# Perceiver kernel: values of the memory attention turned by VectorE and DMAs instead of TensorE

**Profiler page.** The page is one execution under the profiler, slowest core; times in us unless marked ns, Lnnn a source line. Parts: engine busy times, 40 slices in busy tenths (PEclk is TensorE's granted clock), DMA queues, the critical chain, the costliest instruction groups (busy, mean ns, idle before and its releaser), DMA issues. The chain is left out here.

```text
span 2136.0 us, 35519 instructions
## 1 busy us (share of the span) xinstructions
PE 2058.3 (96%) x14806; PEld 1499.0 (70%) x14806; DVE 1230.1 (58%) x2118; ACT 888.0 (42%) x2081; POOL 60.9 (3%) x78
## 2 busy tenths in 40 slices
PE   7999997999999999989999999999999999989999
PEld 6864454688868888744448887778778777775687
DVE  6446687653438888999996112443443534447563
ACT  4233532442333333689993332322322322333342
POOL 0000000000000000200000000000000000000122
PEclk9999998999999999999999999999999999999999
DMA  6300000112010111200021355211311311233001
GB/s 258 106 21 0 2 2 2 60 60 79 20 46 20 60 60 40 99 20 20 1 79 60 101 138 158 82 54 46 91 46 46 91 46 47 69 120 97 1 0 40
DMA packets 80223, 127.59 MB, mean 60 GB/s; under 512 B 7216, under 2 KB 40496, under 8 KB 79600
## 3 DMA queue, kind: packets, MB, share of 16 engines
q1 hardware_dynamic: 80064, 125.32, 18.5%
HBM read 110.23 MB, written 15.07 MB: 59 GB/s over the span
## 5 line engine op out<-in xcount | busy, mean ns | idle before, releaser
L1272 ACT ACTIVATE R<-bank 128x512 f32<-128x512 f32 (+3 forms) x151 | 89.2, 597 | 407.9 <-PE bank L945 325.5
L1538 ACT ACTIVATE R<-R 128x64 f32<-128x64 f32 x896 | 217.0, 342 | 3.3 <-DVE R L2241 3.3
L945 PE MATMUL bank<-cth,wmh 128*128 128x512 f32 x512 | 207.8, 406 | 9.3 <-ACT arena L1643 7.8
L945 PE MATMUL bank<-cth,wml 128*128 128x512 f32 x512 | 202.1, 395 | 0.0
L945 PE MATMUL bank<-ctl,wmh 128*128 128x512 f32 x512 | 201.9, 394 | 0.0
L522 PE MATMUL bank<-XN,arena 128*128 128x512 f32 x320 | 147.2, 612 | 0.0
L945 PEld LDWEIGHTS bank<-cth,wmh 128*128 128x128 f32 x512 | 96.1, 188 | 38.3 <-issue 17.3
L522 PE MATMUL bank<-Y,arena 128*128 128x512 f32 x256 | 115.9, 597 | 1.6 <-ACT H L1581 1.6
L2352 DVE COPY Y<-bank 128x512 f32<-128x512 f32 x128 | 79.2, 681 | 60.5 <-PE bank L994 60.5
L945 PEld LDWEIGHTS bank<-cth,wml 128*128 128x128 f32 x512 | 96.1, 188 | 22.3
L522 PEld LDWEIGHTS bank<-XN,arena 128*128 128x128 f32 x320 | 60.9, 196 | 71.1 <-issue 70.7
(11 more groups left out here) (432 smaller groups left out, 4311.2 us busy)
## 6 DMA issues: line engine op xcount, KB each, us to landing
H<-in_ctxT SPq DMA_DIRECT2D x30, 512.0 KB, 5.1
arena<-in_L_attn_mlp_w SPq DMA_DIRECT2D x8, 1024.0 KB, 5.3
R<-value_rows SPq DMA_DIRECT2D x32, 132.0 KB
arena<-in_L_ffn_Wg SPq DMA_DIRECT2D x4, 1024.0 KB, 6.9
arena<-in_L_ffn_Wu SPq DMA_DIRECT2D x4, 1024.0 KB, 5.2
arena<-in_L_ffn_Wd SPq DMA_DIRECT2D x4, 1024.0 KB, 5.6
arena<-in_downT SPq DMA_DIRECT2D x4, 1024.0 KB, 6.4
arena<-in_up_rows SPq DMA_DIRECT2D x4, 1024.0 KB, 6.7
```

Source lines behind the costliest of these rows:

```text
L945: last = mm(b[:, :].rearrange("p (a c) -> p a c", a=2), w_, c_[:, k, :, :], start=(k == 0 and n_ == 0), stop=(k == 3 and n_ == 2))
L1272: fn(dst, src, ACT.Copy).then_inc(act_bank_free, 1)
L1538: last = fn(into[:, x // 2, h, :, x % 2], RC["Ey"][:, t, h, :], ACT.Copy, scale=RC["Ex"][:, t, h, 8 * j + x:8 * j + x + 1])
```

**Starting point.**

| what | value |
|---|---|
| median of 3 runs | 2138.5 us (2136.87 to 2139.09) |
| the profiled execution, its time | 2137.74 us |
| its span in the profile | 2136.0 us |
| TensorE (PE) busy | 2058.3 us, 96% |
| VectorE (DVE) busy | 1230.1 us, 58% |
| ScalarE (ACT) busy | 888.0 us, 42% |
| mean DMA rate | 60 GB/s |
| value-block transposes (PE, L994) | 512, the first at 1322.2 us, the last at 1891.3 us |
| bank copies to `vt` (DVE, L2352) | 128, 79.2 us |

**Task.**

```python
q = _split_heads(xn @ Wq)
kv = xn @ Wkv
k = _split_heads(kv[..., :INNER])
v = _split_heads(kv[..., INNER:])
mem = _split_heads(memories @ Wm)          # 257 rows a batch
k = jnp.concatenate([k, mem], axis=2)
v = jnp.concatenate([v, mem], axis=2)
dots = jnp.einsum('bhid,bhjd->bhij', q, k) * scale
attn = jax.nn.softmax(dots, axis=-1)
out = jnp.einsum('bhij,bhjd->bhid', attn, v)
```

**Patch.** The 32 transposes by TensorE and the eight bank copies of a pair are gone. VectorE transposes 32x32 blocks of the keys from SBUF to SBUF in four instructions (`turn_values`); SyncE then issues 16 DMAs of 32 partitions each (`move_values`), which put the blocks on their partitions in `vt`. The columns of `vt` stand in another order, so `weighted` reads them in two runs of 32. On TensorE one memory unit (2) now stands right behind the first batch's scores and one (3) behind the second's, and VectorE takes them one at a time. `value_turn` lies where two operands of the earlier projections lay.

```diff
+        value_turn = sb("value_turn", [128, 4, 4, 256])
...
-            def value_blocks(bb):
-
-                for blk in range(2):
-                    for half in range(2):
-                        b = open_dve(("vt", bb, blk, half))
-                        for o in range(4):
-                            last = nc.tensor.transpose(b[:, tl(o)], kts[bb // 2 % 2][:, 4 * half + o, bb % 2, 128 * blk:128 * blk + 128],
-                                                       tab("ident"))
-                        last.then_inc(dve_bank_full, 1)
...
-                            a = 128 * (4 * (g // 2) + c) + 64 * (g % 2)
-                            last = mm(b[32 * c:32 * c + 32, 64 * g:64 * g + 64], lhs[:, 128 * g + 32 * c:128 * g + 32 * c + 32],
-                                      rhs[:, a:a + 64], start=(first and g == 0), stop=stop, tile_position=(row, 32 * c),
+                            o, par = 4 * (g // 2) + c, g % 2
+                            if row is None:
+                                of = rhs[:, 2 * par:2 * par + 2, 32 * o:32 * o + 32]
+                            else:
+                                of = rhs[:, 128 * o + 64 * par:128 * o + 64 * par + 64].rearrange("p (a n) -> p a n", a=2)
+                            last = mm(b[32 * c:32 * c + 32, 64 * g:64 * g + 64].rearrange("p (a n) -> p a n", a=2),
+                                      lhs[:, 128 * g + 32 * c:128 * g + 32 * c + 32], of,
+                                      start=(first and g == 0), stop=stop, tile_position=(row or 0, 32 * c),
                                       skip_group_check=True)
...
+                if i == 0:
+                    pe.wait_ge(values_full, 256 * (bb // 2 + 1))
...
                 attention_scores(b0)
-                value_blocks(b0)
+                fill(2)
                 fill(0, 1)
                 if pr:
                     out_rows(pr - 1)
-                value_blocks(b1)
                 attention_scores(b1)
-                fill(2, 3)
+                fill(3)
...
+            def turn_values(pr):
+
+                on_act(("mem", pr, OT1 - 1))
+                stored(("mem", pr, 3))
+                if pr:
+                    dve.wait_ge(values_full, 256 * pr)
+                for i in range(2):
+                    for blk in range(2):
+                        keys = kts[pr % 2][:, :, i, 128 * blk:128 * blk + 128].rearrange("p o (b k) -> p b o k", b=4)
+                        v.transpose(value_turn[:, 2 * i + blk].rearrange("p b (o k) -> p b o k", o=8), keys).then_inc(values_turned, 1)
...
                 maxima(b0)
-                values(b0)
-                values(b1)
+                if pr and pr + 1 < PAIRS:
+                    memory(pr + 1, (2,))
+                turn_values(pr)
                 maxima(b1)
                 if pr and pr + 1 < PAIRS:
-                    memory(pr + 1)
+                    memory(pr + 1, (3,))
...
+            def move_values(pr):
+
+                sp.wait_ge(values_turned, 4 * (pr + 1))
+                if pr:
+                    sp.wait_ge(dve_bank_full, UV.at[("pv", 2 * pr - 1)] + 1)
+                for a in range(4):
+                    for b in range(4):
+                        sp.dma_start(RD["vt"][32 * b:32 * b + 32, :, a, :], value_turn[32 * a:32 * a + 32, :, b, :]
+                                     ).then_inc(values_full, 16)
...
                     load_pair(pr + 1)
+                move_values(pr)
                 load_sums(2 * pr)
                 load_sums(2 * pr + 1)
```

More of the change, by code:

```diff
@@ L125, in perceiver @@
         last_raw = tab("rot").rearrange("p (k b) -> p k b", k=4)
-        dp_high_odd, dp_low_odd = sb("dp_high_odd", [128, 4, 4, 128], f32r), sb("dp_low_odd", [128, 4, 4, 128], f32r)
+        with ExitStack() as until_last:
+            dp_high_odd, dp_low_odd = (until_last.enter_context(nc.sbuf_tensor(n_, [128, 4, 4, 128], f32r))
+                                       for n_ in ("dp_high_odd", "dp_low_odd"))
+        value_turn = sb("value_turn", [128, 4, 4, 256])
         PIECES = 8
@@ L241, in perceiver @@
         tail_full = [sem(f"tail_full{i}") for i in range(2)]
+        values_turned, values_full = sem("values_turned"), sem("values_full")
         k_full = [sem(f"k_full{i}") for i in range(2)]
@@ L377, in perceiver @@
         RD = region([("vtail", (2, 1024)), ("pt", (4, 512))], base=R2, limit=4096)
-        RD["vt"] = Y[:, :, :]
+        RD["vt"] = Y[:, :, :].rearrange("p b (a n) -> p b a n", a=4)
         kts = [R[:, 5152 * i:5152 * i + 5152].rearrange("p (o i m) -> p o i m", o=8, i=2) for i in range(2)]
@@ L1041, in part @@
                         for c in range(4):
-                            a = 128 * (4 * (g // 2) + c) + 64 * (g % 2)
-                            last = mm(b[32 * c:32 * c + 32, 64 * g:64 * g + 64], lhs[:, 128 * g + 32 * c:128 * g + 32 * c + 32],
-                                      rhs[:, a:a + 64], start=(first and g == 0), stop=stop, tile_position=(row, 32 * c),
+                            o, par = 4 * (g // 2) + c, g % 2
[6 more added lines that the diff above has]
+                                      start=(first and g == 0), stop=stop, tile_position=(row or 0, 32 * c),
                                       skip_group_check=True)
                     return last
-                part(RD["pt"][:, 2 * i], RD["vt"][:, 2 * i], True, 0, False)
-                part(RD["pt"][:, 2 * i + 1], RD["vt"][:, 2 * i + 1], False, 0, False)
+                if i == 0:
+                    pe.wait_ge(values_full, 256 * (bb // 2 + 1))
+                part(RD["pt"][:, 2 * i], RD["vt"][:, 2 * i], True, None, False)
+                part(RD["pt"][:, 2 * i + 1], RD["vt"][:, 2 * i + 1], False, None, False)
                 if i == 0:
@@ L2362, in maxima, with memory @@
                     v.tensor_scalar(small[:, x:x + 2], small[:, x:x + 2], -HD1 ** -0.5, None, ALU.mult).then_inc(S["d_max"], 1)
-            def memory(pr):
-                for o in (2, 3):
+            def memory(pr, units=(2, 3)):
+                for o in units:
                     b = unit(("mem", pr, o))
```

**Effect.** The edit saved 1.6% of the run time.

The changed kernel takes 2101.19 us (median of 4 runs, 2097.93 to 2106.17) against 2137.68 us for the kernel before on the same chip: ratio 0.9836, 95% interval 0.9822 to 0.985, so 1.6% faster, 36.5 us. The forecast of 2078 us had the direction, and the range held the time, but 24 of the 60.5 us forecast did not come. The profiled execution took 2102.5 us, its span is 2100.7 us.

The account below looks back on a forecast made before the run. TensorE's instruction stream was taken to bound the memory attention. 14 steady pairs x 5.06 = 71 us off, less 5 us for the last pair and 5 us for slips: 2138.5 - 61, about 2078 us, range 2060 to 2112.

Parts of the forecast that it names:

- The bound: Memory attention: TensorE's own instruction stream sets the time; the change takes 5.06 us of its path out of a steady pair.
- 14 pairs at 5.06 us, 71 us: Steady pairs: removed transposes and the wait for a score bank (1.84 + 3.22 us each) save 71 us in all.
- The moves: Steady pairs: 2 MB a pair takes 10 to 14 us overlapped, hidden in some 17 us, with some slip.
- the price of the block transposes: VectorE: four 1024-column block transposes a pair at 1.28 us each, 5.1 us, about what the eight bank copies took.
- The feared slowdown: Moves over 25 us a pair, TensorE waits for values in every pair, clock falls, near 2170 us; slower had 0.09.
- The last pair: Last pair: no memory units hide the moves, so 10 to 14 us after the turn cost some 5 us.
- The first pair: First pair of the memory attention: comes out even, neither gain nor loss.
- The slips: Whole kernel: another 5 us set aside for slips, taken off the gain.

**Why the prediction was right in direction and too large.**

**The bound.** The forecast said that TensorE's instruction stream sets the time of a pair. The trace agrees: with 32 transposes fewer a pair, TensorE stays 96% busy, and a pair that no stall disturbs fell from 35.62 to 31.73 us, counted from first scores to first scores.

**The main cause of the 36.5 us.** The transposes left TensorE's stream, and a memory unit stood ready behind the scores to take their place as cover. Both are needed. The kernel before with the new order of memory units alone gained 6 us (ratio 0.997); the moves with the old order of units lost 12 us (ratio 1.0057), because TensorE then idled 1.8 to 3.2 us a pair for a bank behind the scores and ran the next matmuls at a lower clock; together they gained 36.5 us.

**The step that failed: 14 pairs at 5.06 us, 71 us.** It took the whole length of the transposes, and the wait behind them, as gain, and held that the memory unit covers the wait. The 14 pairs gave 43.6 us. The transposes and the wait had been cover for three other things:

- The low part of the next memory rows. ScalarE starts to round them (1.90 us) only when the last memory unit of the pair is done, then VectorE subtracts (2.29 us). With 2.29 us of transposes and a wait of 0.93 us between the scores and the next unit this was hidden; now TensorE waits 0.55 us for it, and the unit starts 1.76 us after the first scores, where the transposes had started after 1.14. With ScalarE's rounding and VectorE's subtraction made in two halves, so that TensorE starts on the first, the wait went and an undisturbed pair fell from 31.73 to 31.12 us. That kernel took 2091.13 us, 9 us less than the changed kernel, but only some 4 us of this come from the wait; most of the rest is a clock that was not lowered in five of its pairs.
- The bank of the previous pair's output rows. The second batch's transposes stood between these rows and the second scores; now the scores follow at once, take 1.55 us to the next unit instead of 1.13, and show a 0.18 us wait for ScalarE.
- TensorE's own stalls, which no engine ends. The kernel before had them in ten pairs, 0.3 to 1.3 us, but there they shortened the wait for ScalarE's bank that followed, and the 11 pairs without an output block took 35.60 us in the mean, as long as an undisturbed one. With that wait gone, a stall of the changed kernel lengthens its pair.

The first two (0.62 and 0.42 us a pair) are nearly all of the 1.16 us by which an undisturbed pair is longer than 35.62 - 5.06 = 30.56 us, 16 us over 14 pairs. The other 11 of the missing 27 us are the stalls and what follows them: six of the pairs without an output block took 0.4 to 2.5 us more than 31.73 us, 8.9 us in sum, and the three with one saved 3.3 us each and not 3.9. In five of the pairs the matmuls behind the stall ran at a lower clock (32 score matmuls in 2.2 us, not 1.21).

**The moves.** The forecast that the moves take 10 to 14 us and are hidden in steady pairs held: 10.3 us of issue and 2.6 us to land, 5.6 us ahead of need. So did the price of the block transposes: 5.1 us was estimated, 4.61 us measured. The feared slowdown, moves of over 25 us that keep TensorE waiting in every pair, did not come.

**The last pair.** 5 us were forecast for moves that nothing hides. The time from its first scores to the end grew by 6.8 us. With TensorE's transposes put back in that pair alone, this stretch was 10.6 us shorter than in the changed kernel and the whole took 2086.4 us. The direct wait of 4.92 us was sized right; the 2.78 us stall in the weighing and the lower clock behind the wait (0.70 over 17 us, 1.00 with the transposes put back) were not foreseen. The first pair came out near even, as forecast: up to the second pair's first scores the changed kernel took 1.5 us more.

**The slips.** 5 us were set aside for slips without a cause; the stalls and what followed them took 11. The stalls have a cause: with 64 instructions more in the first pair alone, they moved by exactly these 32 matmuls and 32 weight loads. From the sixth of the 16 pairs on, the changed kernel's stalls stand within 4 of multiples of 256 records apart in TensorE's list, and each ended 1.2 to 1.8 us after the end of a packet of 16 KB on the instruction queue. By place and time, TensorE waits there for the next block of its own list. The moves do not cause it: the kernel before has none and stalled too. The Trainium skill (Runtime: NRT & Kernel Launch, section "Instruction fetch mechanics") says that an engine's instructions come in blocks of 16 KiB, 256 instructions, and that crossing a block is mostly hidden. The trace agrees with both: 114 packets carried 1.87 MB, and of 44 blocks between the first scores of the second and of the last pair seven brought a stall (0.5 to 1.6 us). It is not settled why a stall of 1.07 us was followed by the lower clock in the changed kernel's profile and one of 1.37 us was not with the last pair put back.

**What to carry to other kernels.**

Work that is taken off the bounding engine may have been hiding a chain behind it: follow each chain that ended while the removed work ran (a rounding, a bank that comes free), and subtract what remains exposed. A wait that goes also stops absorbing irregular stalls ahead of it. Put other work where the removed work stood; without it this change lost time. A transfer that is free in the steady state is paid in the last turn, where nothing is left to hide it, and that turn can keep the old way.

**What the runs showed of the hardware.**

- VectorE's transpose of a 128x1024 fp32 tile in 32x32 blocks from SBUF to SBUF took 1.20 us, less than two bank copies of 128x512 (0.68 us each).
- SyncE issues one of these moves (32 partitions, 128 KB) in about 0.6 us; the 16 of a pair took 10.3 to 11.6 us to issue, and one landed 2.6 us after its issue (median). Here the issue, not the landing, set the length.
- Where TensorE's list was densest (192 small matmuls of the weighing and 32 of the scores, with as many weight loads, in about 4.3 us) it stalled at places that are fixed in the list and moved with it: in the changed kernel within 4 of multiples of 256 records apart, each time until 1.2 to 1.8 us behind the end of a 16 KB instruction packet.
- A lower clock may follow such a stall. The changed kernel's four runs spread over 8.2 us, the longest with the lowest granted clock (0.979 in the mean), the shortest with the highest (0.984). With the split in halves, where no steady pair of the profile was slowed, four runs spread over 1.3 us.
